# VectorE's first side piece ahead of the feature maps in each attention step, and a row quantisation in three parts

### What is the reference?

```python
def fp4_quant_dequant(x):            # blocks of 16 along the last dim
    scale = max(abs(xb)) / 6.0       # at least 1e-12
    q = _GRID[searchsorted(_MID, abs(xb / scale))] * sign(xb) * scale

def _L0_ffn_ref(x, w_gate, w_up, w_down):
    h = silu(fp4_linear(x, w_gate)) * fp4_linear(x, w_up)
    return fp4_linear(h, w_down)     # fp4_linear quantises both of its arguments

def _L0_attn_b_ref(x, wq, wk, wv, wo, proj, ...):
    q = _phi((h @ wq) @ proj); k = _phi((h @ wk) @ proj)      # _phi(z) = elu(z) + 1
    # causal: kv += k v^T, ksum += k; out = q kv / (q ksum + 1e-06)
    x = x + attn @ wo
    x = x + gelu(h2 @ w1 + b1) @ w2 + b2

x = x + _L0_attn_a_ref(_layernorm(x), ...)
x = x + _L0_ffn_ref(_layernorm(x), ...)
x = x + _L0_attn_b_ref(_layernorm(x), ...)
x = x + _L0_ffn_ref(_layernorm(x), ...)
```

### Which lines change?

The call of `early` is put in front of `phi` in the attention step. The quantisation of the rows of the network was in two parts, `ffn_scaled_down` (in `late` of step FRONT) and `ffn_rounded` (in `early` of step FRONT+1). Now it has three: the block scales stay in `late` of FRONT, the division by the scale and the exponent masks stand in `early` of FRONT+1, and the rounding with the scaling up in `late` of FRONT+1. The operations are the same.

```diff
-        def scaled_down(step, eng, src, a, rows):
-            n = src.shape[-1]
-            mx, sc, rc = (qs[k][0:rows, 0:n // NBLK] for k in ("max", "sc", "rc"))
+        def block_scales(step, eng, src, rows):
+            mx, sc, rc = (qs[k][0:rows, 0:src.shape[-1] // NBLK] for k in ("max", "sc", "rc"))
             step(eng.tensor_reduce(mx, in_blocks(src), AX, ALU.max, apply_absolute_value=True))
             step(eng.tensor_scalar(sc, mx, 1.0 / 6.0, 1e-12, ALU.mult, ALU.max))
             step(eng.reciprocal(rc, sc))
+
+        def divided_by_scale(step, eng, src, a, rows):
+            rc = qs["rc"][0:rows, 0:src.shape[-1] // NBLK]
             step(eng.tensor_tensor(in_blocks(a), in_blocks(src), spread(rc, 2, NBLK), ALU.mult))
...
+        def exponents(step, eng, a, m):
             step(eng.tensor_scalar(m.bitcast(I32), a.bitcast(I32), 0x7F800000, None, ALU.bitwise_and))
             step(eng.tensor_scalar(m, m, 1.0, 1.5 * 2 ** 22, ALU.max, ALU.mult))
+
+        def shifted(step, eng, a, m, b_):
             step(eng.scalar_tensor_tensor(b_, a, 1.0 - 2.0 ** -24, m, ALU.mult, ALU.add))
...
                 step(normalise("ffn", f, of(X, f % B), Yf))
-                scaled_down(step, v, Yf[:].rearrange("p c k -> p (c k)"), flat_fm[:, 0:S], P)
+                block_scales(step, v, Yf[:].rearrange("p c k -> p (c k)"), P)
+
+            def ffn_exponents(f):
+                a, m = flat_fm[:, 0:S], flat_fm[:, S:2 * S]
+                divided_by_scale(step, v, Yf[:].rearrange("p c k -> p (c k)"), a, P)
+                exponents(step, v, a, m)
 
             def ffn_rounded(f):
...
-                rounded(step, v, a, m, b_)
+                shifted(step, v, a, m, b_)
...
                     if p == FRONT[f] + 1 and p >= 0:
-                        ffn_rounded(f)
+                        ffn_exponents(f)
...
                     if p == FRONT[f] and p >= 0:
                         ffn_scaled_down(f)
+                    if p == FRONT[f] + 1 and p >= 0:
+                        ffn_rounded(f)
...
             for p in range(NS):
                 causal(p)
                 own_heads(p)
+                early(p)
                 if p < NS - 1:
                     phi(p + 1)
-                early(p)
                 divided(p)
                 late(p)
```

More of the change, by code:

```diff
@@ L335, in scaled_down, with rounded @@
             step(eng.reciprocal(rc, sc))
+        def divided_by_scale(step, eng, src, a, rows):
+            rc = qs["rc"][0:rows, 0:src.shape[-1] // NBLK]
             step(eng.tensor_tensor(in_blocks(a), in_blocks(src), spread(rc, 2, NBLK), ALU.mult))
-        def rounded(step, eng, a, m, b_):
+        def scaled_down(step, eng, src, a, rows):
+            block_scales(step, eng, src, rows)
+            divided_by_scale(step, eng, src, a, rows)
+        def exponents(step, eng, a, m):
             step(eng.tensor_scalar(m.bitcast(I32), a.bitcast(I32), 0x7F800000, None, ALU.bitwise_and))
             step(eng.tensor_scalar(m, m, 1.0, 1.5 * 2 ** 22, ALU.max, ALU.mult))
+        def shifted(step, eng, a, m, b_):
             step(eng.scalar_tensor_tensor(b_, a, 1.0 - 2.0 ** -24, m, ALU.mult, ALU.add))
+        def rounded(step, eng, a, m, b_):
+            exponents(step, eng, a, m)
+            shifted(step, eng, a, m, b_)
         def scaled_up(step, eng, a, m, b_, dst, rows):
@@ L744, in _ @@
                         if k == 3:
+                            ffn_exponents(0)
                             ffn_rounded(0)
@@ L780, in _ @@
                         if c == 1:
+                            ffn_exponents(1)
                             ffn_rounded(1)
@@ L861, in _ @@
             ffn_scaled_down(7)
+            ffn_exponents(7)
             ffn_rounded(7)
```

### What does the profiler show before the change?

How to read it: one execution, slowest core, us unless ns; L and a number is a source line. 1 busy time by engine, 2 the same in 40 slices (tenths; PEclk the granted TensorE clock), 3 DMA queues, 4 the chain that set the end, 5 groups by cost and what they waited for, 6 DMA issues and landing times.

```text
span 782.8 us, 12049 instructions
## 1 busy us (share of the span) xinstructions
PE 649.0 (83%) x4231; PEld 532.6 (68%) x4231; DVE 510.8 (65%) x1353; ACT 294.8 (38%) x608; POOL 227.6 (29%) x286
## 2 busy tenths in 40 slices
PE   3998798998779767989988998999979969993744
PEld 3677687767758645777776876877868757872523
DVE  4369865466956873886668657875795575738135
ACT  1513324303342223334544374346544644350221
POOL 1167610454571224221222032212230321015022
PEclk9859889757997687999999998999999999996766
DMA  6300000000000000000000000000000000000000
GB/s 165 142 1 2 1 2 0 1 0 1 1 1 1 1 0 1 1 2 1 1 1 1 3 1 1 1 1 1 1 1 15 1 1 1 4 13 0 15 0 13
DMA packets 7393, 7.81 MB, mean 10 GB/s; under 512 B 1190, under 2 KB 6822, under 8 KB 7206
## 3 DMA queue, kind: packets, MB, share of 16 engines
q1 hardware_dynamic: 7334, 7.04, 2.9%
HBM read 5.47 MB, written 1.57 MB: 9 GB/s over the span
## 4 chain that ended last, share of the span: by engine, by line
PE 55%; DVE 29%; issue 8%; ACT 4%; POOL 2%; DMA 0%; POOLq 0%; DVEq 0%; SPq 0%; ACTq 0%
PE PS L1442 5%; PE PS L1519 4%; PE PS L1396 4%; PE PS L1547 3%; PE PS L1489 3%; PE PS L1490 3%; PE PS L1528 3%; DVE LBD L451 3%; DVE fb L341 2%; PE PS L1463 2%; PE PS L1496 2%; PE PS L1558 2%; PE PS L1545 2%; DVE LAT L619 2%; PE PS L1573 2%
## 5 line engine op out<-in xcount | busy, mean ns | idle before, releaser
L619 DVE SCALAR_TENSOR_TENSOR LAT<-PS,LXc 128x512 f32<-128x512 f32 x64 | 41.2, 686 | 74.7 <-ACT LXc L1135 74.7
L1547 PE MATMUL PS<-kT,R 128*128 128x65 f32 x512 | 72.5, 265 | 0.8 <-POOL LBD L953 0.7
L1547 PEld LDWEIGHTS PS<-kT,R 128*128 128x128 f32 x512 | 68.7, 194 | 5.5 <-issue 4.1
L951 POOL TENSOR_TENSOR LBD<-LBD 128x130 f32<-128x130 f32 x32 | 13.3, 415 | 180.8 <-DVE LBD L647 180.8
L640 DVE TENSOR_TENSOR R<-PS,w_a 128x512 f32<-128x512 f32 x64 | 41.1, 683 | 36.1 <-PE PS L1519 36.1
L1067 ACT COPY LTb<-PS 128x256 f32<-128x256 f32 x80 | 28.5, 374 | 86.3 <-PE PS L1381 86.0
L1128 ACT ACTIVATE LXc<-PS 128x512 f32<-128x512 f32 x64 | 38.2, 597 | 60.4 <-PE PS L1489 52.1
L1396 PE MATMUL PS<-LXc,LTb 128*128 128x128 f32 (+1 forms) x384 | 59.9, 304 | 0.0
L1396 PEld LDWEIGHTS PS<-LXc,LTb 128*128 128x128 f32 x384 | 56.7, 223 | 2.5 <-issue 1.2
L1519 PE MATMUL PS<-LAT 64*128 64x128 f32 x512 | 39.7, 297 | 17.3 <-DVE LTb L659 17.3
L875 POOL TENSOR_TENSOR nrstd<-nvar,mhalf 128x4 f32<-128x4 f32 x24 | 24.6, 1025 | 93.0 <-DVE nvar L384 92.9
(11 more groups left out here) (252 smaller groups left out, 1589.3 us busy)
## 6 DMA issues: line engine op xcount, KB each, us to landing
w_b<-pack_b SPq DMA_DIRECT2D x1, 3011.0 KB, 12.9
X<-x SPq DMA_DIRECT2D x4, 256.0 KB, 3.5
y<-X SPq DMA_DIRECT2D x4, 256.0 KB, 2.3
w_a<-pack_a SPq DMA_DIRECT2D x1, 322.5 KB, 4.9
zscr<-pows SPq DMA_DIRECT2D x1, 256.0 KB, 2.0
zscr<-YTf SPq DMA_DIRECT2D x1, 256.0 KB, 2.7
decay_t<-zscr SPq DMA_DIRECT2D x4, 64.0 KB, 2.2
su<-gate SPq DMA_DIRECT2D x1, 176.0 KB
```

The lines of the kernel that those rows point to most:

```text
L619: v.scalar_tensor_tensor(to[:, p % 2], bk, 0.0, ex, ALU.max, ALU.add).then_inc(e[n + "_ready"], 1)
L1547: ins = t.matmul(to[:, h * DV:(h + 1) * DV], SC[:, p % 2, c, h, :], VV[:, p % 2, c, h, :], start=(c == 0), stop=True, skip_group_check=True)
```

### How fast was the old version?

| | before |
|---|---|
| time, median of 3 | 781.3 us |
| the profiled execution | 784.58 us, its span 782.8 us |
| TensorE matmuls busy | 649.0 us (83%) |
| VectorE busy | 510.8 us (65%) |
| ScalarE busy, GpSimd busy | 294.8 us (38%), 227.6 us (29%) |
| mean granted clock of TensorE | 0.88 |
| share of the chain that ended last | TensorE 55%, VectorE 29%, issue 8% |
| TensorE idle before the scores (L1519), ended by the division (L659), whole span | 17.3 us |

### What did the forecast say?

TensorE was taken to set the pace in the attention steps, except where its scores wait for VectorE's division. The terms 13 + 2 - 2.5, about 12.5 us, took 781.3 to 769 us, between 759 and 780.

### Did it help?

New time over old: 0.9619, so faster.

| | before | after |
|---|---|---|
| time, median of 4 | 779.42 us | 750.53 us |
| ratio, 95% interval | | 0.9619 (0.9572 to 0.9666) |
| the profiled execution, its span | 784.58, 782.8 us | 747.90, 746.1 us |
| from the first scores of step 0 to those of step 31 | 394.33 us | 366.50 us |
| of it TensorE matmuls busy, idle | 359.47, 34.86 us | 351.91, 14.59 us |

A forecast was written before the change was run, and what follows sets the result against it.

The forecast's parts named there:

- The scores' wait for the division: 13 of 17.3 us go.: Attention steps: TensorE waits 17.3 us before the next scores for VectorE's division; 13 us of it was forecast to go.
- something else in some steps: Attention steps: the scores would in some steps wait for another thing, so 13 us was taken of 17.3 us.
- The piece is cut to 1.5 us, so that it fits into the idle 2.30.: VectorE before the maps: the early quantisation piece, three operations of 1.5 us together, fits into the 2.30 us idle time.
- Only that wait, and the MLP's, shrink.: TensorE's waits: gains counted were 13 us at the scores and 2 us at the MLP's rows.
- A wait costs its own length.: TensorE in the attention steps: the 13 us of scores' wait removed was counted as 13 us of time.
- The MLP's single wait gives 2 us.: TensorE's single 3.7 us wait for the MLP's rows: division and late pieces ending sooner bring say 2 us.
- The transposes of the quantised rows wait 2 to 3 us longer, for the late part.: Transposes of the quantised rows: perhaps 0.5 us more wait in each of five steps, 2 to 3 us lost.
- The side piece might wait for GpSimd and delay the maps.: Maps over 2 us late in a dozen steps, ending near 790 us; slower by over 1% was given 0.07.

### Why the prediction had the direction and missed the size

The main cause of the outcome is the order: with `early` in front of the feature maps and the quantisation left in two parts the kernel took 754.15 us (ratio 0.9666), with the quantisation in three parts alone 778.34 us (0.9956), against 780.84 us before; with both it took 750.53 us (0.9619), against 779.42. From step 2 to step 30 the order alone and the whole change take the same time, 343.09 and 342.99 us, where the kernel before took 366.80, so those 23.8 us come with the order. VectorE used to stand idle for 74.7 us before its maps, waiting for ScalarE's exponentials, and did the side piece only then, ahead of the division on which the next scores wait. Now the piece stands in that idle time, of which 33.6 us are left. In all the attention steps TensorE's idle time fell from 34.86 to 14.59 us and its matmul time from 359.47 to 351.91 us, 27.8 us together.

The forecast was 769 us, between 759 and 780; the mechanism that it named, the side piece in the idle time and the division sooner, was right, and the sum, 12.5 us, was less than half of what came, because it counted a gain at two waits of TensorE only and let each wait cost its own length. Term by term:

- *The scores' wait for the division: 13 of 17.3 us go.* All 17.3 us went, so this term was too small by 4.3 us. Holding 4 us back for "something else in some steps" had no row behind it.
- *The piece is cut to 1.5 us, so that it fits into the idle 2.30.* It took 1.80 us and fitted, but it did not have to: with the quantisation left whole, 3.06 us long, three of its five steps took the same 10.46 us.
- *Only that wait, and the MLP's, shrink.* This is the first step that failed: it put the other waits of TensorE at nothing. The late pieces behind the division end sooner too, which the forecast credited to the MLP alone, and with them the mask and the states of the next step: the transposes of the attended rows wait 4.5 instead of 9.3 us for those states (6.0 with the order alone), and the 1.6 us of the output projection for VectorE are gone, 6.4 us together. In the waits of TensorE before the change, 390 to 690 us, this row stands between the two that the forecast counted (line waited for, us, times, longest):

```profile
PE PS L1536 <- DVE LBD L647: 7.8, 4, 2.7
```

  The chain that ended last showed it as well; here is the end of such a wait (start us, us, what; the normalisation and its gain are a late piece, line 640 is the mask, 647 the states, 1536 the transposes):

```profile
427.36 0.70 DVE YY L394
...
428.69 0.51 DVE R L640
...
429.97 0.48 DVE LBD L647
430.46 0.14 issue
430.59 0.86 PE PS L1536 x4
```

- *A wait costs its own length.* This is the second step that failed: in steps 2 to 30 the same matmuls took 329.89 us where they had taken 334.55, 4.7 us less (329.39 with the order alone), at a higher clock. Windows of the kernel before around two such waits (us from the span's start, us, then the busy time of TensorE's matmuls (instructions), its weight loads, VectorE, ScalarE and GpSimd; last the granted clock, the DMA share and GB/s; the second holds a wait, the third what follows):

```profile
414.00:428.00 14.00, 13.62 (x106) 11.21 (x104) 11.21 (x41) 6.40 (x16) 4.20 (x5) 1.00 0.00 1
428.00:430.59 2.59, 0.00 (x0) 0.03 (x1) 2.56 (x6) 1.63 (x3) 0.07 (x1) 1.00 0.00 0
430.59:434.59 4.00, 4.00 (x22) 4.00 (x22) 3.86 (x8) 0.59 (x1) 0.76 (x2) 0.57 0.01 4
434.59:440.00 5.41, 5.41 (x55) 5.12 (x55) 4.11 (x12) 1.25 (x3) 0.00 (x0) 1.00 0.01 3
...
475.77:481.00 5.23, 5.23 (x25) 3.97 (x26) 5.09 (x10) 0.69 (x1) 1.39 (x1) 0.50 0.00 0
```

  TensorE did nothing for 2.59 us, then ran 4 us at a granted clock of 0.57, near the 1.2 GHz level, before it was back at 2.4. The last window follows a wait of 3.10 us and stands at 0.50. A third such stretch is in step 9, behind a wait of 1.91 us for the division (0.58 from 410.07 to 412.00 us). With the whole change these steps have a clock of 1.00, and so they have with the order alone. That this is no chance was shown with the order changed in the second half only: steps 0 to 15 kept the old waits and the old clock and took 203.13 us against 203.10 before, steps 16 to 30 took 181.17 against 191.23, which was idle time alone. Which wait is followed by half clock was not settled: in step 21 of the kernel before a wait of 2.71 us was followed by a clock of 1.00. The Trainium skill, "TensorE: Matmul & The Clock Gate", section "HAM oscillation — how this bites in real kernels", tells of a kernel whose matmuls start at the low clock after each wait for a transfer; the 0.57 here agrees in kind, though not every wait here is followed by such a stretch.
- *Attention step 0.* The other 2.9 us of the 7.6 that the matmuls lost lie here, and they are not shown to be the change's. Step 0 before, with the whole change, and with the order alone (columns as in the windows just above):

```profile
301.79:315.77 13.98, 12.77 (x69) 9.78 (x69) 6.98 (x22) 3.40 (x8) 4.09 (x4) 0.78 0.00 0
293.65:304.06 10.41, 9.86 (x69) 7.34 (x69) 7.88 (x22) 3.56 (x9) 4.64 (x4) 1.00 0.00 0
295.85:308.41 12.56, 12.56 (x70) 9.70 (x69) 7.14 (x21) 3.40 (x8) 4.64 (x4) 0.75 0.00 0
```

  The order alone leaves the low clock there, and so do the three parts alone (0.76). Why the profiled execution of the whole change has none stays open; it may be chance.
- *The MLP's single wait gives 2 us.* It gave nothing: 3.7 us before and after.
- *The transposes of the quantised rows wait 2 to 3 us longer, for the late part.* They wait 1.9 us in the steps. This is the price of the three parts, and it stands against steps that gain from the shorter early piece (with the order changed step 10 takes 11.85 us with three parts and 14.02 without, step 11 14.09 and 12.74). In sum the parts bring 0.1 us beside the order in steps 2 to 30; the intervals of the two ratios overlap.
- *The side piece might wait for GpSimd and delay the maps.* The values' wait for the maps rose only from 4.0 to 5.4 us.

The idle terms close: 17.3, 4.8 (attended rows), 1.6 (output projection) and another 1.6 (two waits for rows of the memory layer in steps 0 and 1) less 1.9 (quantised rows), 1.4 (values) and 1.4 (outputs waiting for GpSimd's state sums, 2.1 from 0.7) is 20.6 us, of 20.3 measured. That the place of the work is what counts, and not that its results came sooner, was shown with 45 us of additions that nothing reads: put in front of the maps of the kernel before they cost 15.3 us, behind them 47.0 us. The advice of the Trainium skill, "Perfetto Trace Analysis", section "Optimization Strategy", is to look for the gaps of the engine that limits and for whatever releases it; the scores' 17.3 us are such a gap, and closing it worked here.

One thing no run here explains: the part before the first scores took 293.1 to 301.8 us in the profiled executions, 301.79 and 293.08 of them with the same code up to there. The 8.1 us by which it was shorter in the trace after are not credited to the change, nor are the 2.9 us of step 0.

### What carries over to other kernels?

When an engine idles for another in every step and then does work of another stage ahead of what the limiting engine waits for, move that work into the idle time. Read the idle length and the piece's length off the timeline, and hold back a part of the wait only for a row that shows what will be waited for instead; here the whole wait went. Look also at the waits further round the loop that the same delay feeds, and look at the granted clock in windows just behind each wait of TensorE: part of what a wait costs can lie there. Compare the clock with a kernel that has one part of the change alone before it is credited: here the low clock of the first step went with the whole change and stayed with the order alone. Splitting the piece to fit brought 0.1 us in the 343 us of steps 2 to 30: what moves behind the division is waited for somewhere else.

### What did the runs show of the hardware?

Work of VectorE in front of the maps runs at the same time as GpSimd's two sums of chunk states, and these became longer. Two additions of 128x512 that nothing reads were put into every step of the kernel before: in front of the maps, then behind them (columns: busy us, mean ns, idle before):

```profile
L956 POOL TENSOR_TENSOR LBD<-LBD 128x130 f32<-128x130 f32 x31 | 24.3, 783 | 173.4 <-DVE LBD L647 173.4
L958 POOL TENSOR_TENSOR LBD<-LBD 128x130 f32<-128x130 f32 x31 | 23.1, 744 | 2.4
```

```profile
L956 POOL TENSOR_TENSOR LBD<-LBD 128x130 f32<-128x130 f32 x31 | 12.8, 414 | 176.3 <-DVE LBD L647 176.3
L958 POOL TENSOR_TENSOR LBD<-LBD 128x130 f32<-128x130 f32 x31 | 12.8, 414 | 2.4
```

GpSimd's additions of 128x130 took 783 and 744 ns beside VectorE's additions and 414 ns without them; in the whole change the first took 525 ns in the mean, against 415 before. VectorE was slower there too: in the whole change its two operations on the exponent masks (128x512) took 524 and 523 ns in the mean, five of each, where the kernel before, which did them behind the maps, took 417 and 427. TensorE's outputs then waited 8.2 us for GpSimd with the additions in front and 1.4 us with them behind. The Trainium skill, "SBUF — State Buffer", section "SBUF: two separate sides", states that a VectorE operation with two SBUF inputs and a GpSimd operation that reads SBUF hold a shared pair of ports in turn, each for its whole length. The additions here have two such inputs, and the near doubling agrees.

The clock told a second thing: with the additions in front the scores waited no longer than before (16.9 against 17.3 us), and yet the matmul time rose by 9.1 us, as other steps fell to a low clock (0.79 in step 3, 0.73 in step 21, both 1.00 before). In step 21 the wait before the transposes of the attended rows was 2.71 us before and 2.76 us with the additions, and the clock right behind it 1.00 (571.78 to 576.00 us) and 0.50 (569.55 to 575.00 us). So the length of a wait did not decide that alone, and the runs do not say what did.
